# Plain fp32 products in place of three fp32r products of split operands, in a two-layer transformer kernel

**Profiler page.** How to read it: one execution, slowest core, us unless ns; L and a number is a source line. 1 busy time by engine, 2 the same in 40 slices (tenths; PEclk the granted TensorE clock), 3 DMA queues, 4 the chain that set the end, 5 groups by cost and what they waited for, 6 DMA issues and landing times.

```text
span 1226.3 us, 13999 instructions
## 1 busy us (share of the span) xinstructions
PE 1003.2 (82%) x4268; PEld 767.7 (63%) x4268; DVE 910.7 (74%) x1265; ACT 460.2 (38%) x968; POOL 634.3 (52%) x506
## 2 busy tenths in 40 slices
PE   5999999985633258988979778897879999999996
PEld 4888877753322146766757557675667777767774
DVE  5555444699999988898897988889786556555555
ACT  4323334232110024534535343453534445444442
POOL 0011125476476556786865876686665444443442
PEclk8999999999855569999989898998999999999998
DMA  5200000000000012222212121221223223333230
GB/s 169 64 1 1 1 12 34 2 0 1 0 1 0 1 32 73 91 64 72 91 60 63 67 87 60 74 90 60 73 72 99 90 91 95 101 104 95 91 92 31
DMA packets 28361, 70.65 MB, mean 58 GB/s; under 512 B 4480, under 2 KB 9856, under 8 KB 28288
## 3 DMA queue, kind: packets, MB, share of 16 engines
q1 hardware_dynamic: 28288, 69.76, 18.2%
HBM read 67.65 MB, written 2.10 MB: 57 GB/s over the span
## 4 chain that ended last, share of the span: by engine, by line
PE 37%; DVE 32%; issue 11%; ACT 9%; POOL 6%; ACTq 0%; DVEq 0%; POOLq 0%
PE bank L1435 13%; DVE sb_il L1343 9%; PE bank L1410 9%; PE attention_o L402 4%; ACT sb_ih L1268 3%; PE attention_s L375 3%; DVE sb_pv L1075 3%; ACT sb_guh L1240 3%; DVE sb_pv L1072 2%; DVE sb_X L318 2%; DVE sb_pv L1076 2%; DVE sb_score L1044 2%; PE bank L533 1%; ACT sb_sel L1239 1%; POOL sb_prod L965 1%
## 5 line engine op out<-in xcount | busy, mean ns | idle before, releaser
L1343 DVE TENSOR_TENSOR sb_il<-sb_inter,sb_ih 128x512 fp32r<-128x512 f32 x132 | 172.9, 1310 | 147.9 <-ACT sb_ih L1268 147.3
L1287 POOL TENSOR_TENSOR sb_dl<-sb_w_experts,sb_dh 128x256 fp32r<-128x256 f32 x132 | 111.7, 846 | 285.4 <-ACT sb_dh L1232 284.2
L1410 PE MATMUL bank<-sb_XH,sb_guh 128*128 128x512 f32 x528 | 218.7, 414 | 16.1 <-POOL sb_gul L1295 11.6
L1410 PE MATMUL bank<-sb_XH,sb_gul 128*128 128x512 f32 x528 | 213.5, 404 | 0.0
L1410 PE MATMUL bank<-sb_XL,sb_guh 128*128 128x512 f32 x528 | 213.4, 404 | 0.0
L1232 ACT CAST sb_dh<-sb_w_experts 128x256 fp32r<-128x256 f32 x132 | 53.6, 406 | 339.8 <-PE bank L1435 339.8
L1295 POOL TENSOR_TENSOR sb_gul<-sb_w_experts,sb_guh 128x512 fp32r<-128x512 f32 x132 | 178.0, 1348 | 0.0
L1435 PE MATMUL bank<-sb_ih,sb_dh 128*128 128x512 f32 x264 | 112.7, 427 | 36.9 <-DVE sb_il L1343 36.7
L965 POOL TENSOR_TENSOR sb_prod<-sb_rope 128x1024 f32<-128x1024 f32 x48 | 126.8, 2653 | 18.5 <-DVE sb_rope L1032 16.6
L1410 PEld LDWEIGHTS bank<-sb_XH,sb_guh 128*128 128x128 f32 x528 | 102.9, 195 | 45.0 <-POOL sb_gul L1295 14.0
L1410 PEld LDWEIGHTS bank<-sb_XH,sb_gul 128*128 128x128 f32 x528 | 103.0, 195 | 24.1
(11 more groups left out here) (209 smaller groups left out, 2025.8 us busy)
## 6 DMA issues: line engine op xcount, KB each, us to landing
sb_w_experts<-in_experts SPq DMA_DIRECT2D x132, 448.0 KB, 3.2
sb_xf<-in_xT SPq DMA_DIRECT2D x4, 512.0 KB, 7.1
sb_X<-in_x SPq DMA_DIRECT2D x1, 2048.0 KB, 13.6
out<-sb_y_experts SPq DMA_DIRECT2D x8, 256.0 KB, 2.2
sb_l_wf<-in_l_wqkv SPq DMA_DIRECT2D x1, 768.0 KB, 4.7
sb_wf<-in_wqkv SPq DMA_DIRECT2D x1, 512.0 KB, 5.7
sb_wf<-in_wqkv SPq DMA_DIRECT2D x1, 256.0 KB, 2.8
sb_l_wof<-in_l_wo SPq DMA_DIRECT2D x1, 256.0 KB, 4.6
```

Source lines behind the costliest of these rows:

```text
L1287: nc.gpsimd.tensor_tensor(dl[:, n % 2], w[:, n % RING, 512:768], dh[:, n % 2].bitcast(F32), ALU.subtract).then_inc(dl_ready, 1)
L1343: nc.vector.tensor_tensor(il[:, i, :], inter[:, i, :], ih[:, i, :].bitcast(F32), ALU.subtract).then_inc(il_ready, 1)
L1410: mm = pe.matmul(dst[:], wt[:, i, 256 * kc + o:256 * kc + o + P], x[:, kc, s], start=m == 0, stop=m == 5)
```

**Starting point.**

| | before |
|---|---|
| median of 3 runs | 1226.54 us |
| profiled execution, span | 1226.3 us |
| TensorE busy (matmul / weight load) | 1003.2 us (82%) / 767.7 us |
| VectorE busy | 910.7 us (74%) |
| ScalarE busy | 460.2 us (38%) |
| GpSimd busy | 634.3 us (52%) |
| mean granted TensorE clock | 0.925 of full |
| DMA, mean over the span | 58 GB/s |

**Computes.**

```python
x = L0_attn_input                                    # (2, 1024, 256)
x = layernorm(x + attn0(x))                          # one head of width 256, softmax over 1024 keys
x = layernorm(x + ffn0(x))                           # silu(x@Wg*s_g) * (x@Wu*s_u) @ Wd * s_d, int8 weights, 1024 wide
x = layernorm(x + attn1(x))                          # 16 heads of 16, rotary; scores of the 16 heads of ONE token
                                                     # among themselves: einsum('bshd,bstd->bsht', q, k)
x = layernorm(x + moe1(x))                           # 64 experts of inner width 64, top 8 of 64, computed for all:
# gu = einsum('nh,eih->nei', x, gu_w); inter = silu(gate) * up * W[n, e]
# out = einsum('nei,ehi->nh', inter, dp_w) + sigmoid(x@sh_gate1) * shared_ffn(x)
```

**Patch.** High and low tiles go; each operand is one float32 tile, and each product of three (or two) fp32r matmuls is one plain float32 matmul. The casts and subtractions that made the halves go with them, in all stages, and with them their semaphores. The ring of expert weights grows from 3 to 6 slots, is read by TensorE directly and is freed by the down product; the selection matrices are loaded and cast once instead of in every step. The loads of the first block are reordered, and q and k are evicted by ScalarE and VectorE with one pass each. The core of the diff:

```diff
 # layer 0 projections (the scores and the heads' products alike)
-                        mms = [(w[:, kc, col], x[:, kc, s]) for kc in range(KC)
-                               for w, x in ((wh, XH), (wh, XL), (wl, XH))]
-                        for i, (l, r) in enumerate(mms):
-                            mm = pe.matmul(ps[n % 4][:], l, r, start=i == 0, stop=i == len(mms) - 1)
+                        for kc in range(KC):
+                            mm = pe.matmul(ps[j][:], w[:, kc, col], XT[:, kc, s], start=kc == 0, stop=kc == KC - 1)
...
 # FeedForward.pe_gates
-            mms = [(w[:, kc, P * i:P * i + P], x[:, kc, 512 * ch:512 * ch + 512]) for kc in range(2) for x in (self.XH, self.XL)]
-            for j, (l, r) in enumerate(mms):
-                mm = pe.matmul(dst[:], l, r, start=j == 0, stop=j == len(mms) - 1)
+            for kc in range(2):
+                mm = pe.matmul(dst[:], w[:, kc, P * i:P * i + P], self.XT[:, kc, 512 * ch:512 * ch + 512],
+                               start=kc == 0, stop=kc == 1)
...
 # FeedForward.pe_down
-        if m < self.SPLIT:
-            pe.wait_ge(self.il_ready, m + 1)
-            parts = (self.ih, self.il)
-        else:
-            pe.wait_ge(self.inter_ready, m + 1)
-            parts = (self.inter,)
+        pe.wait_ge(self.inter_ready, m + 1)
...
 # expert stage, ScalarE
-                    split_down(n + 1)
-                    split_gates(n + 2)
-                    act.wait_ge(inter_ready, n + 1)
-                    if n >= 2:
-                        act.wait_ge(down_done, n - 1)
-                    nc.scalar.copy(ih[:, n % 2, :], inter[:, n % 2, :]).then_inc(ih_ready, 1)
...
 # expert stage, GpSimd
-                    split_down(n + 1)
...
-                    split_gates(n + 2)
...
 # expert stage, VectorE
-                def low(n):
-                    i = n % 2
-                    dve.wait_ge(ih_ready, n + 1)
-                    if n >= 2:
-                        dve.wait_ge(down_done, n - 1)
-                    nc.vector.tensor_tensor(il[:, i, :], inter[:, i, :], ih[:, i, :].bitcast(F32), ALU.subtract).then_inc(il_ready, 1)
...
 # expert stage, TensorE
-                    pe.wait_ge(gul_ready, n + 1)
+                    pe.wait_ge(w_in[i], 16 * (n // RING + 1))
...
-                        mms = [(wt, x, kc) for kc in range(2) for wt, x in ((guh, XH), (guh, XL), (gul, XH))]
-                        for m, (wt, x, kc) in enumerate(mms):
-                            mm = pe.matmul(dst[:], wt[:, i, 256 * kc + o:256 * kc + o + P], x[:, kc, s], start=m == 0, stop=m == 5)
+                        for kc in range(2):
+                            mm = pe.matmul(dst[:], w[:, i, 256 * kc + o:256 * kc + o + P], XT[:, kc, s], start=kc == 0, stop=kc == 1)
...
-                    pe.wait_ge(dl_ready, n + 1)
-                    pe.wait_ge(il_ready, n + 1)
+                    pe.wait_ge(inter_ready, n + 1)
...
-                        for m, (wt, x) in enumerate(((dh, ih), (dh, il), (dl, ih))):
-                            mm = pe.matmul(p_y[hc][:], wt[:, i, P * hc:P * hc + P], x[:, i, :],
-                                           start=p == 0 and m == 0, stop=p == STEPS - 1 and m == 2)
+                        mm = pe.matmul(p_y[hc][:], w[:, n % RING, 512 + P * hc:512 + P * hc + P], inter[:, n % 2, :],
+                                       start=p == 0, stop=p == STEPS - 1)
```

More of the change, by code:

```diff
@@ L99, in load_weights @@
             sp.dma_start(x[:], d[name]).then_inc(self.i8_in, 16)
+        for x, name in ((self.wqkv, "l1_wqkv"), (self.wo, "l1_wo"), (self.router, "router")):
+            sp.dma_start(x[:], d[name].rearrange("(c p) n -> p c n", p=P)).then_inc(self.w_in, 16)
     def angles(self, dve, link):
@@ L197, in _ @@
             def _(sp):
[L198 removed]
+                wt, xt = (d[name].rearrange("(c p) n -> p c n", p=P) for name in ("wqkv", "xT"))
                 for ch in range(NCH):
                     if ch < 2:
[L201 removed]
+                        sp.dma_start(w[:, :, W_PARTS[ch]], wt[:, :, W_PARTS[ch]]).then_inc(w_in[ch], 16)
@@ L221, in _ @@
-                prepare.sines(act)
[L222 to L228, removed]
+                    for o in range(2):
+                        act.wait_ge(qk_done, 4 * ch + o + 1)
+                        nc.scalar.activation(q[:, o, 512 * ch:512 * ch + 512], ps[o][:], ACT.Identity,
+                                             bias=bqk[:, o:o + 1]).then_inc(q_out, 1)
@@ L232, in _ @@
                 nc.vector.memset(half[:], -0.5).then_inc(half_set, 1)
+                prepare.angles(dve, chained(dve, v_chain))
+                dve.wait_ge(bias_in, 32)
                 for ch in range(NCH):
[L234 to L252, removed]
+                    for o in range(2):
+                        dve.wait_ge(qk_done, 4 * ch + 2 + o + 1)
+                        nc.vector.tensor_scalar(kk[:, o, 512 * ch:512 * ch + 512], ps[2 + o][:], bqk[:, 2 + o:3 + o], None,
+                                                ALU.add).then_inc(k_out, 1)
                     for j in range(TPC):
@@ L279, in _ @@
                         ts = slice(P * t, P * t + P)
-                        mms = [(x[:, kc, ts], w[:, kc, 2 * H:3 * H]) for kc in range(KC)
-                               for x, w in ((XH, wh), (XL, wh), (XH, wl))]
-                        for i, (l, r) in enumerate(mms):
-                            mm = pe.matmul(ps[4 + t % 4][:, 0:H], l, r, start=i == 0, stop=i == len(mms) - 1)
+                        for kc in range(KC):
+                            mm = pe.matmul(ps[4 + t % 4][:, 0:H], XT[:, kc, ts], w[:, kc, 2 * H:3 * H],
+                                           start=kc == 0, stop=kc == KC - 1)
                         mm.then_inc(v_done, 1)
@@ L329, with __init__ @@
     H = 256
-    def __init__(self, k, c, prepare, XH, XL, X, ident, half, qh, ql, kh, kl, V):
+    def __init__(self, k, c, prepare, XT, X, ident, half, q, kk, V):
         nc = self.nc = k.nc
-        self.XH, self.XL, self.X, self.ident = XH, XL, X, ident
-        self.qh, self.ql, self.kh, self.kl, self.V = qh, ql, kh, kl, V
+        self.XT, self.X, self.ident = XT, X, ident
+        self.q, self.kk, self.V = q, kk, V
         self.T = X.shape[1]
@@ L371, in pe @@
                 ks = slice(b * S + 512 * half_, b * S + 512 * half_ + 512)
-                mms = [(q[:, kc, ts], kk[:, kc, ks]) for kc in range(2)
-                       for q, kk in ((self.qh, self.kh), (self.qh, self.kl), (self.ql, self.kh))]
-                for i, (l, r) in enumerate(mms):
-                    mm = pe.matmul(self.p_s[t % 2][:, 512 * half_:512 * half_ + 512], l, r,
-                                   start=i == 0, stop=i == len(mms) - 1)
+                for kc in range(2):
+                    mm = pe.matmul(self.p_s[t % 2][:, 512 * half_:512 * half_ + 512], self.q[:, kc, ts], self.kk[:, kc, ks],
+                                   start=kc == 0, stop=kc == 1)
             mm.then_inc(self.scores_ready, 1)
@@ L548, in pe_down @@
         for hc in range(2):
-            for j, x in enumerate(parts):
-                w = self.wd[:, i, P * hc:P * hc + P]
-                mm = pe.matmul(self.p_y[hc][:], w if m < self.SPLIT else w.bitcast(F32), x[:, m % 2, :],
-                               start=i == 0 and j == 0, stop=i == self.IT - 1 and j == len(parts) - 1)
+            mm = pe.matmul(self.p_y[hc][:], self.wd[:, i, P * hc:P * hc + P], self.inter[:, m % 2, :],
+                           start=i == 0, stop=i == self.IT - 1)
         mm.then_inc(self.down_done, 1)
@@ L712, with __init__ @@
     VALUE_HEADS = 6
-    def __init__(self, k, c, d, XH, XL, X, ident, half, cos, sin, wh, wl, woh, wol, rh, rl, WT, WS, banks, x_split, spread, sums_read):
+    def __init__(self, k, c, d, XT, X, ident, half, cos, sin, wqkv, wo, router, w_in, WT, WS, banks, x_turned, spread, sums_read):
         nc = k.nc
@@ L862, in _project @@
         ts = slice(P * t, P * t + P)
-        pe.wait_ge(self.x_split, t // 2 + 1)
-        mms = [(x, w, kc) for kc in range(2) for x, w in ((self.XH, self.wh), (self.XL, self.wh), (self.XH, self.wl))]
+        pe.wait_ge(self.x_turned, t // 2 + 1)
+        if t == 0:
+            pe.wait_ge(self.w_in, 48)
         for kind, cols, width, done in (("qk", slice(0, 512), 512, self.qk_ready), ("v", slice(512, 768), 256, self.v_ready)):
             self.wait_bank(pe, kind, t)
-            for n, (x, w, kc) in enumerate(mms):
-                mm = pe.matmul(self.bank(kind, t)[:, 0:width], x[:, kc, ts], w[:, kc, cols], start=n == 0, stop=n == 5)
+            for kc in range(2):
+                mm = pe.matmul(self.bank(kind, t)[:, 0:width], self.XT[:, kc, ts], self.wqkv[:, kc, cols], start=kc == 0, stop=kc == 1)
             mm.then_inc(done, 1)
@@ L879, in _output @@
     def _output(self, pe, t):
-        pe.wait_ge(self.al_ready, t + 1)
+        pe.wait_ge(self.aT_out, t + 1)
         self.wait_bank(pe, "o", t)
```

(58 more changed lines are left out.)

293 lines of the change are left out of this document (85 added, 208 removed).

**Predicted.** The prediction priced the change in TensorE time per 512-column product, with VectorE bounding the heads. Late steps +25, shared steps -5, feed-forward +40, attention +11 and projections -5 gave +66, 1292 us; it forecast 1288 us, between 1245 and 1322.

**Effect.** The kernel now needs 3.0% more time.

The changed kernel takes 1267.08 us (median of four runs, 1265.63 to 1267.85) against 1234.01 us for the kernel before in its four runs (1223.88 to 1246.98). The kernel before has a slower state, into which some of its runs fall, so the ratio is taken from fast runs alone: 1.0301, 95% interval 1.0219 to 1.0382, where the two medians would give 1.027. The changed kernel is slower. The profiled execution of the changed kernel took 1267.85 us, with a span of 1266.0 us; that of before has a span of 1226.3 us, so these two differ by 39.7 us. The forecast was slower, 1288 us, between 1245 and 1322.

What follows compares the result with a forecast made beforehand.

Steps and rivals of the forecast that it cites:

- two passes each: TensorE: two plain fp32 matmuls show as four records, two passes each, taking 1.72 us, 0.86 each.
- Feed-forward, forecast +40: Feed-forward, 32 slots with 1.6 us more TensorE work each: +20 in the first ones beside attention, +20 from 200 to 330 us.
- about half shows: Feed-forward from 200 to 330 us: VectorE busy 112 of 130 us, TensorE 105, so about half the extra work shows, +20.
- Late steps, forecast +25: Late expert steps without heads: from 5.0 us each to 5.4 with nothing left to wait for; some 60 steps give +25 us.
- Attention and projections, forecast +11 and -5: Attention scores: 64 products at 0.17 us more, +11 us; projections start earlier without splits, -5 us.
- The steps shared with the heads, forecast -5: 72 expert steps beside heads, 6.7 us each: VectorE and GpSimd lose subtractions, heads' lumps still delay TensorE; -30 to +20, taken -5.
- the sum of +66: Whole kernel: 25 - 5 + 40 + 11 - 5 = +66 us, giving 1292 us.
- 1.3 us: Steps shared with heads: VectorE loses a subtraction of 1.3 us per step.
- The heads alone, forecast unchanged: Heads alone, 330 to 440 us, VectorE full and TensorE a third busy: this stretch stays as it is.
- the chance of not slower: Whole kernel: faster by over 2% 0.06, within 2% 0.16; slower by over 2% 0.78.
- The way out named in the prediction: Shared steps drop to TensorE's 6.0 us (-50), feed-forward hides its extra work behind VectorE (+15): about 1225 us.

**Why the prediction was right in direction and too high.**

**The main cause: TensorE's price per product.** The kernel became slower because a plain fp32 product costs TensorE more than the two or three fp32r products in its place: the feed-forward took 37.8 us more and the late expert steps with the end 29.4, against 28 that the steps shared with the heads gave back. The prediction took that price from rows of the kernel before: a plain fp32 matmul of 512 columns 0.86 us, three fp32r 0.69, two 0.46. That is what the changed kernel shows (a pair every 1.72 us), and the runs show that it sets the time of the stretches that got longer. With the feed-forward's gate and up products alone put back to two fp32r matmuls the kernel took 1236.4 us, 31 less than the changed 1267.1, with slots of 3.6 in place of 5.2 us. With the expert steps' products alone put back to three fp32r each, and no subtraction (the low halves left out, so this is no kernel to use), it took 1159.4 us, 108 less, with late steps of 4.42 in place of 5.38 us. The kernel before with nothing but its expert steps' products made plain took 1289.9 us, and its late steps were the changed kernel's 5.38 us. So the change paid for the splits it removed with more TensorE time, on an engine that had no room for it in these places.

The Trainium skill, "FP8 and Floating Point Precision", section "TensorE Precision Notes", says that a true fp32 product takes four passes through the array. The trace agrees in kind: 0.86 us is 3.7 times an fp32r matmul's 0.23. The prediction's "two passes each" counts the profile's records, two for each plain matmul; the profile does not show passes.

**Feed-forward, forecast +40: right, +37.8.** Its first twelve slots went from 44.8 to 66.6 us (+21.8, forecast +20) and the rest from 111.2 to 127.2 (+16, forecast +20 by "about half shows"). In the first part two errors cancel: the prediction counted 1.6 us more TensorE work for each slot, but the first seven slots' down products had been two fp32r matmuls each, which by the same prices makes 0.8 us more there (an estimate); and TensorE had not been quite full, with 3.2 us a slot for 2.8 us of products.

**Late steps, forecast +25: right, +29.4.** 5.38 us a step was forecast as 5.4. The kernel before had 4.91, of which 4.42 are products, as the run with fp32r products and no subtractions showed. The rest was, as forecast, the wait for the low half of `inter`, and by the trace ScalarE's order stands behind it: in 54 of 55 late steps the cast of `inter` ran right behind the casts of a later step's weights, which had waited for TensorE's down product, and it began 1.6 us (median) after `inter` was ready. No run moved that cast forward, so this was not tried.

**Attention and projections, forecast +11 and -5: +8.0 and -0.5.** In attention TensorE had stood idle 3.4 us between 50 and 175 us and now did so for 0.8, which is about what is missing of the 11. The projections began 2.6 us earlier (first matmul at 5.7 in place of 8.3 us), and a later wait of 4.2 us for the subtraction of q's low half went too, but they spent all that on their own dearer products, which the term had left out.

**The steps shared with the heads, forecast -5: wrong in size, -28.** This is the step that failed, and 23 of the 26 us by which the sum of +66 missed the +39.7 of the two profiles. The prediction took a step before at 6.7 us and said that TensorE would need 6.0 us after the change, but that lumps of the heads' work on VectorE would still hold it up, so that next to nothing was gained. They did not: in the changed kernel TensorE is busy 430 of the 440 us of this stretch, 6.1 us a step, almost the 6.0 that the prediction gave to TensorE alone. Nor had a step been 6.7 us, a count in one window of 60 us: the 72 steps took 468 us, 6.5 each. The price was right (the shared stretch of the kernel before with plain products and all splits is 497 us, 29 more), the relief too small. The four corners of this stretch, in us (468 the kernel before, 440 the changed one, 497 the kernel before with plain products, 389 the changed one with fp32r products):

| | splits in every step | no subtraction |
|---|---|---|
| three fp32r matmuls | 468 | 389 |
| one plain matmul | 497 | 440 |

The relief is 57 us with plain products and 79 with fp32r ones; in the fp32r row the granted clock rose as well (0.94 to 0.98), and no run parts the two. The relief isn't one engine's. VectorE's half of the splits (the cast of `inter`, its subtraction and the wait for it), put back alone into the changed kernel, cost 13 us, GpSimd's (casts and subtractions of the weights) alone 3, both together 58. Three things bear on why both cost more than their sum, and no run parts them.

The first is room. In the changed kernel VectorE is busy 281 of 440 us, with its own half 349 of 453, with GpSimd's 319 of 443: one half goes largely into idle time, and TensorE stands idle only 17 or 9 us, against 10 in the changed kernel. With both VectorE is busy 423 of 498 us, and TensorE stands idle 51.

The second is that VectorE's work gets longer beside GpSimd's: the halves alone add 68 and 38 us to VectorE's busy time, both together 142. In the changed kernel with VectorE's half put back, 57 of its 72 subtractions ran with no GpSimd instruction beside them and took 0.68 us each; the 15 that met one had a median of 1.30 us and went up to 2.83 (overlaps counted in the trace, over 50 ns; GpSimd's spans are rough). With both halves 61 of 72 met one, with a median of 1.51. The "1.3 us" that the prediction took for the price of a subtraction was twice what it costs alone; and an addition of the heads grew from 0.68 to 3.11 us, because the splits moved it beside a multiplication of the heads on GpSimd. The change took 129 us of busy time from VectorE in that stretch (410 to 281), not the 95 of the subtraction.

The third is ScalarE's order. With both halves the casts of the weights wait for TensorE's down product (228 us of ScalarE's idle time in the stretch; with GpSimd's half alone, none), and the cast of `inter` comes behind them: it began 1.4 us (median) after `inter` was ready, with VectorE's half alone 0.03 us. VectorE waited 50 us for that cast in place of 15.

The Trainium skill, "SBUF — State Buffer", section "Who interferes with whom", says that a VectorE instruction with two inputs in SBUF contends with a GpSimd instruction that reads SBUF. The trace agrees: the subtraction (two inputs in SBUF) stretched from 0.68 to a median of 1.3 to 1.5 us, while the product `inter`, one of whose inputs is in PSUM, took 0.69 us in every kernel, beside GpSimd or not.

**The clock was not what shortened that stretch.** Its mean granted clock rose from 0.94 to 0.99 of full with the change, as its short drops to half (1.2 of 2.4 GHz) fell from 15 to 2. But the kernel before with plain products and all splits had 0.98 there and took 497 us. In the late stretch it was 0.99 before and after.

**The heads alone, forecast unchanged: -7.0.** With the feed-forward nearly back at its old speed this stretch was still 119.3 us, and 127.1 us in the kernel before with only its expert steps' products changed. So it comes from something else the change removed there, of which VectorE's two small subtractions per tile (4 us in this stretch, where VectorE is busy 118 of 125 us) are the likeliest; it wasn't tried alone.

**Where the chance of not slower went.** The way out named in the prediction needed the shared steps to drop to TensorE's 6.0 us, for -50, and the feed-forward to hide its extra work behind VectorE, for +15. The first nearly happened, with 6.1 us, but was worth only 28 us, since the steps had started from 6.5 and not 6.7. The second did not happen: TensorE was nearly full in the first slots already, and in the changed kernel it is busy all of the time from 200 to 330 us. The forecast of 1288 us lies 4 below the prediction's own sum of 1292, for which it gives no reason.

**What to carry to other kernels.**

Price a change of operand type in TensorE time first, from two neighbouring timeline rows of the kernel at hand, and apply it stretch by stretch: it counts in full where TensorE is already back to back, and the relief of the other engines counts only where they were the bound. The two need not fall in the same stretch: here the feed-forward, whose int8 weights needed only two fp32r matmuls per product, lost 38 us by the change (31 of the total came back with fp32r gate and up products), and the steps shared with the heads gained 28. Don't add up what removed pieces of work cost one by one when they sit on engines that slow each other or wait for each other; take both away, or put both back, in one run.

**What was not expected of the hardware.**

The same VectorE subtraction (128x512, both inputs in SBUF) took 0.68 us alone and up to 2.83 us beside GpSimd, so its mean in a profile (1.32 us before) says as much of its neighbour as of itself. A heads' addition of the same size took 0.68 us in the changed kernel and 3.11 us with all subtractions of the expert steps back, and what it met there was GpSimd's multiplication for the heads, which both kernels have: a change in one place can cost time in another by moving two instructions side by side. GpSimd's half of the splits, 160 us of subtractions over 72 steps, was nearly free (3 us) until VectorE had a subtraction of its own in each step.
